# Attention with a mixture-of-experts gate: weighing all eight experts' outputs on ACT, stored with the expert innermost

### What does this kernel compute?

```python
xn = layernorm(x)
# attention without softmax: product of two score matrices, causal
pattern = where(causal, (q1 @ k1.T) / D * (q2 @ k2.T) / D, 0)
s = (pattern @ v).reshape(B, T, C) @ Wout.T
# experts
gate = softmax(xn @ Wg); top_val, top_idx = top_k(gate, 2)
top_w = top_val / (sum(top_val) + 1e-9)
x_experts = einsum('btd,edm->btem', xn, We)          # 8 outputs of 128 for each row
F = sum(take(x_experts, top_idx) * top_w, over the chosen)
out = x + s * silu(F)
```

### What was edited?

`wF` is stored as rows x outputs x experts instead of rows x experts x outputs. ACT weighs both halves, four activations for each half; every activation writes 128 elements that lie eight elements apart. Half 0 of chunk n+1 stands at the end of ACT's step n, behind `yT`; half 1 stays where it was. DVE's `weigh` is gone, and its reduction reads `wF` in the order in which it lies.

```diff
-        wF = sb("wF", [P, E, C])
+        wF = sb("wF", [P, C, E])
...
 (ACT)
-            def weigh(at, first):
-                act.wait_ge(wgt_ok, at(1))
-                act.wait_ge(f_mm[1], at(1))
-                if not first:
-                    act.wait_ge(f_ready, at(0))
-                for e in range(EB):
-                    mul = nc.scalar.activation(wF[:, EB + e, :], p_f[1][:, e * C:(e + 1) * C], ACT.Copy,
-                                               scale=wgt[:, EB + e:EB + e + 1])
-                mul.then_inc(wF_ready[1], 1)
+            def weigh(at, half, first=False):
+                if half == 0:
+                    act.wait_ge(wgt_ok, at(1))
+                    if not first:
+                        act.wait_ge(f_ready, at(0))
+                act.wait_ge(f_mm[half], at(1))
+                for e in range(half * EB, (half + 1) * EB):
+                    mul = nc.scalar.activation(wF[:, :, e], p_f[half][:, (e - half * EB) * C:(e - half * EB + 1) * C],
+                                               ACT.Copy, scale=wgt[:, e:e + 1])
+                mul.then_inc(wF_ready[half], 1)
...
             mask_state(now, 0, True)
+            weigh(now, 0, True)
             def step(at, c, first, last):
                 if not last:
                     values(after(at, 1), (c + 1) % NCH)
-                weigh(at, first)
+                weigh(at, 1)
...
                 nc.scalar.mul(yT[:, :], p_y[:, 0:P], 0.5 / (D * D)).then_inc(yT_ready, 1)
                 if in_first(at) and c < NW:
                     copy_w_hi(c)
+                if not last:
+                    weigh(after(at, 1), 0)
...
 (DVE)
-            def weigh(at):
-                dve.wait_ge(wgt_ok, at(1))
-                dve.wait_ge(f_mm[0], at(1))
-                nc.vector.tensor_tensor(wF[:, 0:EB, :], p_f[0][:, :].rearrange("p (e m) -> p e m", e=EB),
-                                        wgt[:, 0:EB].unsqueeze(2).to_broadcast([P, EB, C]),
-                                        ALU.mult).then_inc(wF_ready[0], 1)
             def sum_experts(at, c):
                 for half in range(2):
                     dve.wait_ge(wF_ready[half], at(1))
-                nc.vector.tensor_reduce(f[c % 2][:, :], wF[:, :, :].rearrange("p e m -> p m e"), AX.X,
+                nc.vector.tensor_reduce(f[c % 2][:, :], wF[:, :, :], AX.X,
                                         ALU.add).then_inc(f_ready, 1)
...
-            weigh(now)
...
                 if not last:
-                    weigh(nxt)
                     mask_scores(nxt, m)
```

### What did one profiled run look like?

One profiled execution on the slowest core, in us unless ns is written; L12 is line 12 of the kernel. 1 busy time (PEld: TensorE's weight loads), 2 busy tenths in 40 slices (PEclk: granted clock), 3 DMA queues, 4 the chain that ended last, 5 costly groups with the idle time before them and its releaser, 6 DMA issues. The chain is left out here.

```text
span 347.3 us, 11112 instructions
## 1 busy us (share of the span) xinstructions
PE 309.8 (89%) x4008; PEld 183.9 (53%) x4008; DVE 316.4 (91%) x831; ACT 167.1 (48%) x676; POOL 230.8 (66%) x373
## 2 busy tenths in 40 slices
PE   5997999989998899889999899898998899988983
PEld 2342655555655555555655455555655455655542
DVE  1769799899998999989998999989999999999993
ACT  2344355455444544555545455445545545554540
POOL 2456488667765776667767677767866677667642
PEclk9998799999999999999999999999999999999997
DMA  7700000000000000000000000000000000000000
GB/s 193 171 2 4 8 2 10 9 10 8 10 10 0 8 8 8 8 8 8 0 8 8 8 8 8 8 0 8 8 8 8 8 8 6 1 9 9 9 9 15
DMA packets 11442, 5.50 MB, mean 16 GB/s; under 512 B 1440, under 2 KB 11424, under 8 KB 11424
## 3 DMA queue, kind: packets, MB, share of 16 engines
q1 hardware_dynamic: 10592, 5.06, 5.5%
q10 hardware_dynamic: 832, 0.20, 0.3%
HBM read 3.16 MB, written 2.10 MB: 15 GB/s over the span
## 5 line engine op out<-in xcount | busy, mean ns | idle before, releaser
L384 PE MATMUL bank<-kv,s2m 64*64 64x64 f32 x2048 | 74.3, 223 | 0.0
L384 PEld LDWEIGHTS bank<-kv,s2m 64*64 64x64 f32 x2048 | 65.5, 136 | 16.6 <-issue 12.8
L640 POOL TENSOR_TENSOR kv<-rot,vl 128x1024 f32<-128x1024 f32 x32 | 62.4, 1951 | 2.5
L830 DVE TENSOR_REDUCE f<-wF 128x128 f32<-128x1024 f32 x32 | 61.8, 1930 | 0.0
L370 PE MATMUL bank<-q2Th,k2T 32*64 32x256 f32 x512 | 52.5, 398 | 3.4 <-ACT q2Th L578 0.3
L632 POOL TENSOR_TENSOR rot<-trig 128x128 f32<-128x128 f32 x64 | 29.1, 454 | 35.6 <-DVE trig L766 35.6
L860 DVE TENSOR_TENSOR qZ<-bank,rot 128x512 f32<-128x512 f32 x64 | 43.9, 686 | 8.6 <-PE bank L412 8.0
L695 POOL TENSOR_TENSOR rstd<-vare,cst 128x1 f32<-128x1 f32 x32 | 20.9, 652 | 39.2 <-DVE vare L745 39.2
L766 DVE TENSOR_TENSOR trig<-bank,cst 128x512 f32<-128x512 f32 x64 | 40.9, 679 | 4.0 <-PE bank L285 3.6
L850 DVE TENSOR_TENSOR s2m<-bank,cst 128x512 f32<-128x512 f32 x64 | 40.9, 680 | 1.9 <-PE bank L370 1.9
L555 ACT ACTIVATE dS<-bank,cst 128x128 f32<-128x128 f32 (+1 forms) x128 | 34.8, 355 | 15.3 <-PE bank L346 14.6
(11 more groups left out here) (78 smaller groups left out, 562.2 us busy)
## 6 DMA issues: line engine op xcount, KB each, us to landing
x_sb<-in_L_attn_x SPq DMA_DIRECT2D x8, 256.0 KB, 5.4
out<-res SPq DMA_DIRECT2D x32, 64.0 KB, 1.5
w_e<-in_L_ffn_We SPq DMA_DIRECT2D x1, 512.0 KB, 4.9
cst<-shape_consts SPq DMA_DIRECT2D x1, 134.5 KB, 2.3
w_raw<-in_L_attn_Wq SPq DMA_DIRECT2D x2, 64.0 KB, 3.3
w_raw<-in_L_attn_Wk ACTq DMA_DIRECT2D x1, 64.0 KB, 2.4
w_raw<-in_L_attn_Wv ACTq DMA_DIRECT2D x1, 64.0 KB, 3.3
w_raw<-in_L_attn_Wout ACTq DMA_DIRECT2D x2, 32.0 KB, 3.3
```

The lines of the kernel that those rows point to most:

```text
L384: mm = pe.matmul(p_z[half][rows, slot * ZF:(slot + 1) * ZF], s2m[p][rows, half * HB + slot, :], kv[p][rows, h * ZF:(h + 1) * ZF], start=(s ...
L640: nc.gpsimd.tensor_tensor(kv[p][:, :].rearrange("p (h d i) -> p h d i", h=H, d=D), k1.unsqueeze(2).to_broadcast([P, H, D, D]), v.unsqueeze ...
L830: nc.vector.tensor_reduce(f[c % 2][:, :], wF[:, :, :].rearrange("p e m -> p m e"), AX.X, ALU.add).then_inc(f_ready, 1)
```

### How fast was the old version?

| what | value |
| --- | --- |
| median of 3 runs | 350.13 us (348.67 to 350.4) |
| the profiled execution's own time | 349.16 us |
| its span in the profile | 347.3 us |
| DVE busy | 316.4 us (91%) |
| PE busy | 309.8 us (89%) |
| POOL busy | 230.8 us (66%) |
| PEld busy | 183.9 us (53%) |
| ACT busy | 167.1 us (48%) |

### What did the forecast say?

It took DVE and TensorE as nearly full, TensorE's idle time capping the gain. A new wait of 0.6 to 0.7 us against 0.60 regained a chunk, plus a small part of 11 us for strided writes, gave 354 us, range 342 to 366.

### Did it help?

The kernel now needs 0.6% more time.

| | before | after |
| --- | --- | --- |
| median of 20 runs | 348.69 us (346.73 to 350.4) | 350.89 us (349.24 to 354.25) |
| after to before | | 1.006, 95% interval 1.0037 to 1.0083 |
| span of the profiled execution | 347.3 us | 349.1 us |
| DVE busy | 316.4 us (91%) | 299.7 us (86%) |
| PE busy | 309.8 us (89%) | 314.7 us (90%) |

What follows compares the result with a forecast made beforehand.

Steps and rivals of the forecast that it cites:

- this wait: TensorE's expert products of the next chunk wait for ACT's weighing of half 0 behind yT: 0.6 to 0.7 us a chunk.
- the 0.60 us regained in every chunk: TensorE's idle time before the transpose of y, the most a faster DVE can win: 0.60 us a chunk, about 19 us.
- strided writes: ACT's writes at a stride of eight elements: 0.35 us per four activations, 11 us in all, a small part counted.
- 1.39 us of DVE's work a chunk: Work leaving DVE: its 680 ns weighing and the shortening of its reduction over experts; 44 us in 32 chunks.
- the 1220 it gave: DVE's reduction over experts should fall from 1930 ns towards 1220 ns, the time of the reduction of qZ.
- The way it named to be wrong: The new wait stays hidden, TensorE regains its full 0.60 us a chunk, and the time is about 331 us.

### Why was the prediction right in its mechanism and wrong in its size?

**What cost the gain.** The main cause of the measured 350.89 us against 348.69 us is where ACT weighs the first four experts: behind yT, the copy that itself waits for the transposed y. TensorE may not write that bank for the next chunk before. With this weighing moved ahead of yT, and nothing else changed, the kernel took 333.09 us, 17.8 us less. In the changed kernel TensorE waited 11.0 us for the weighing and its wait for y, which a faster DVE was to shorten, fell by just 11.0 us, from 18.6 to 7.6. The prediction named this wait, put it at 0.6 to 0.7 us a chunk (the products start 0.65 us later behind the transpose, 1.86 instead of 1.21), and said that it would use up what TensorE could regain; that step was right.

**Which of the two waits.** The same weighing also delays vl, the copy on which DVE's next products wait (9.2 us in all). With the weighing ahead of yT and vl left as late as it was, the kernel took 347.64 us: two chunks in four fell from 10.1 to 9.74 us, and one, in which vl came 2.67 instead of 1.92 us behind the transpose, grew to 10.48. Giving DVE vl early but TensorE the bank still later gave 382.51 us, with chunks of 10.65 us where the clock was full. So TensorE's wait is the longer limit where vl is no later than in the change, and DVE's late start comes 0.36 us behind it. The two are not independent: y still ends 0.05 to 0.06 us before its transpose, and DVE now meets TensorE's late results (it takes xnT, which ACT copies from TensorE's bank, 0.04 us after the copy ends, at 213.18; in the kernel before, the copy had ended 0.78 us earlier). The prediction had not named vl.

**The size: the step that failed is the 0.60 us regained in every chunk.** The forecast was 354 us, 3.9 us over the 350.13 it started from: 0 to 0.1 us lost in each of 32 chunks, as 0.6 to 0.7 us of delay against 0.60 regained, and a small part of 11 us for strided writes. The 0.60 us are a mean over unlike chunks. In mid-kernel three in four had only 0.33 to 0.54 us of wait for y to give; behind the delayed products everything came 0.65 to 0.77 us later, 0.39 to 0.48 us came back at the end, and the chunk lost 0.31 us (9.80 to 10.11 in the mean of three). The fourth, the first of a sequence, met almost none of the new wait (its products start 0.12 us later) and gained 0.49 us (10.85 to 10.36). There the order of the work differs: TensorE waited 0.5 us for the gate of the chunk before, 3.5 us over 7 sequences, and with the short reduction this wait is gone; with the long reduction put back, and ACT still weighing all eight, it came back (3.6 us). Together 0.43 us are lost in four chunks, 0.11 us a chunk: that this lies at the edge of the forecast's 0 to 0.1 is luck, two errors that nearly cancel.

**The measured 2.2 us.** They are 350.89 against the 348.69 that 20 runs gave for the kernel before, so 1.4 us of the forecast's 3.1 us miss come from its base, three runs with a median of 350.13. The 2.2 us also hold a difference of TensorE's granted clock (its share of 2.4 GHz). In the two profiles, the six full sequences in the middle took 241.3 us before and 245.6 after, 4.4 us more, of which 1.7 are one chunk of 11.81 us at a clock of 0.86. The start won 2.2 us back, above all as the first chunk before took 13.73 us at 0.75 and after 10.98 at 1.00, and the end 0.3. At the same mean clock of 0.988, three runs of the kernel before (beside the experiments) took 347.5 to 347.8 us and four of the changed kernel 350.9 to 351.1: the change costs about 3.3 us there.

**DVE's saving.** The prediction counted 1.39 us of DVE's work a chunk, 44 us in all. The reduction fell as it said, from 1930 to 1199 ns against the 1220 it gave. But DVE's busy time fell by 16.7 us only. Part of the difference is overlap of neighbouring operations; in the sum of durations 45.2 us went and 11.3 came back in chosen_first and 4.6 in wgt (small operations that pick the first expert and scale the weights), and 1.9 in xn. In the kernel before, kv on POOL ran beside the long reduction and chosen_first came as it ended:

```profile
209.66 1.95 POOL L640 TENSOR_TENSOR kv<-rot,vl 128x1024 f32<-128x1024 f32 x1
...
211.49 0.21 DVE L785 TENSOR_SCALAR chosen_first<-cst,idx 128x8 f32<-128x8 f32 x1
```

In the changed kernel DVE reaches chosen_first earlier against kv, and it lasts until kv ends, at 212.35:

```profile
210.40 1.95 POOL L644 TENSOR_TENSOR kv<-rot,vl 128x1024 f32<-128x1024 f32 x1
...
211.66 0.71 DVE L789 TENSOR_SCALAR chosen_first<-cst,idx 128x8 f32<-128x8 f32 x1
```

The Trainium skill, in "SBUF — State Buffer", section "Who interferes with whom", says that DVE and GpSimd share a port pair on which the later one is blocked until the other is done; that a tensor_scalar, as chosen_first is, can take it when its operands allow a two-port mode, and an operation with two inputs in SBUF takes it against a GpSimd operation that reads SBUF; and that a tensor_reduce never contends on trn2. The trace agrees: chosen_first ends within 0.02 us of kv, while the reduction, which begins before kv and runs 0.57 us beside it, keeps its 1.20 us. In this chunk wgt lasts in the same way to the end of another operation of POOL, res (214.05 and 214.02). None of this is the main cause here, for the 333.09 us were reached with chosen_first at 733 ns in the mean. The length of chosen_first is part of why the layout alone is worth nothing: with DVE still weighing four experts the kernel took 350.65 us against 349.04, the reduction's 23.4 us being lost to chosen_first (15.8 us) and to DVE's strided write of its weighing (13.6 us).

**Strided writes on ACT.** The prediction's bound was 0.35 us for four activations and it counted a small part; four took 1.26 to 1.32 us instead of 1.15, so 0.11 to 0.17. That term was about right. The writes are not the main cost, for the 333.09 us were reached with the same strided writes. Nor are they nothing: with adjacent writes, and the strided reduction that goes with them, the products started 0.14 us earlier and two chunks in four took 9.87 and 9.89 us instead of 10.12 and 10.10, but the first chunk of a sequence took 10.89 instead of 10.36 and the kernel 353.26 us. As chosen_first was short there too, what the writes alone cost stays open.

**The way it named to be wrong**, 331 us with the new wait hidden, is close to what the kernel does once the weighing stands ahead of yT (333.09 us), but not where the change put it.

### What carries over to other kernels?

When work moves to an engine with idle time, look at what it stands behind there: four activations put after a copy that waits for the end of the chunk closed a loop through TensorE, and moved a few instructions up, ahead of that copy, they were worth 17.8 us. Work out the loop with the order on the new engine, and for each kind of step by itself, since here three chunks in four lost and the fourth gained, and a mean wait fitted neither. And ask what a shortened operation had run beside: DVE's next small operation fell into POOL's long one and lasted until its end.

### What did the runs show of the hardware?

- A DVE operation on 128 x 8 elements that takes 0.21 us alone took 0.7 us beside a GpSimd operation of 1.95 us, ending 0.02 us behind it, in the form with one tensor input and in the form with two (0.71 and 0.73 us in the rows above); with the weighing ahead of yT it took 0.88 us in most chunks.
- A write with a stride of eight f32 cost DVE much more than ACT: 128 x 512 elements from PSUM went from 680 to 1107 ns, while four activations of 128 x 128 went from 1.15 to about 1.28 us. The Trainium skill, in "SBUF — State Buffer", under "Door 1: The DMA port swizzle", puts the free stride at four fp32 elements; both rows agree that eight is not free, and only the runs show how differently the two engines pay.
- The granted clock was lowest, 0.943 over the execution, with half 0 weighed behind vl, where TensorE stood 0.83 to 0.84 us in 27 chunks for it; stretches at 1.00, the 2.4 GHz level, with chunks of 10.6 us, took turns with stretches that held time at 1.2 GHz, such as one at 0.75 in the mean with chunks of over 13 us. In the changed kernel, where it stood 0.39 to 0.49 us in three chunks of four, the clock was 0.991, with one chunk at 0.86. The length of the waits does not settle it: the kernel before, with waits of 0.33 to 0.81 us in mid-kernel, had 0.983 in its profile. What makes the clock fall in one chunk and not in the next was not tried.
